# A graph attention layer on one core: one packed range per window, A's low half moved, statistics of x on ScalarE

## The edit

Three parts. The first chunk and the number of groups of a window are packed into one whole number (first chunk times 64 plus groups); VectorE loads this one value and takes the two apart in registers, where it loaded a first and a last chunk. TensorE loads the number of groups as before. The statistics of x move from VectorE's `bn_stats` (one per round, rounds 12 to 21) to ScalarE, which makes two passes over each tile of x: sums in rounds 8 to 12 and sums of squares of the differences from the mean in rounds 16 to 20, two tiles to a round. In the second stage the low half of A is made after the second product of the biases of a head instead of after the last, and GpSimd starts the next load of weights ahead of its sum over partitions and no longer waits for that sum (VectorE does, before it writes over the terms).

```diff
--- before.py
+++ after.py
@@ -45,6 +45,9 @@
 BLK_SHIFT = 17
 BLK_MUL = (1 << BLK_SHIFT) // SB + 1
 assert all((n * BLK_MUL) >> BLK_SHIFT == n // SB for n in range(N)) and N * BLK_MUL < 1 << 24
+
+PACK = 64
+assert CH // J < PACK and CH * PACK < 1 << 24
 CONSTS = 8
 
 HT_AT = 111104
@@ -153,7 +156,7 @@
     HI_AT[_n] = max(HI_AT[_n], HI_AT[_n - 1])
     LO_AT[_n] = max(LO_AT[_n], LO_AT[_n - 1] + (LOADS[_n][0] != KM))
 
-STATS_AT, VAR_AT, SCALE_AT, RELU_AT, BACK_AT = 12, 23, 26, 27, AT[("B", H - 2, KT - 1)] + 2
+SUMS_AT, MEAN_AT, SQUARES_AT, VAR_AT, SCALE_AT, RELU_AT, BACK_AT = 8, 14, 16, 22, 26, 27, AT[("B", H - 2, KT - 1)] + 2
 M0_AT = AT[("M", H - 1, KT - 1)] + 2
 
 
@@ -184,17 +187,16 @@
         bkq = sb("bkq", [P, H * KT], F32)
         bkq4 = sb("bkq4", [P, H], F32)
         tiny = sb("tiny", [P, 1], F32)
-        stats = sb("stats1", [P, NT, 6], F32)
-        mv = sb("mv1", [P, NT, 2], F32)
+        spent = sb("spent", [P, D], F32)
+        sums, negative_mean, squares = (sb(x, [P, NT], F32) for x in ("sums1", "negative_mean1", "squares1"))
         std, rstd, nmr = (sb(f"{x}1", [P, NT], F32) for x in ("std", "rstd", "nmr"))
         ends = sb("ends", [CB, TB, 2], F32)
         down, up = sb("down", [CB, TB], F32), sb("up", [CB, TB], F32)
         vals, rng = sb("vals", [CB, 2, NW], F32), sb("rng", [CB, 2, NW], F32)
         first_chunk, chunks = sb("first_chunk", [1, NW], F32), sb("chunks", [1, NW], F32)
         groups_i = sb("groups_i", [1, NW], I32)
-        to_last = sb("to_last", [1, NW], F32)
-
-        win_range = sb("win_range", [1, 3, NW], I32)
+
+        win_range = sb("win_range", [1, 2, NW], I32)
 
 
         logs = [sb(f"log_round{s}", [P, KW, SB], F32) for s in range(LOG_SLOTS)]
@@ -222,7 +224,7 @@
         pad_done, consts, tiny_done, zero_done = sem("pad_done"), sem("consts"), sem("tiny_done"), sem("zero_done")
         step_d, dw_done, gt_done, vals_done, rng_done = (sem("dve_step"), sem("dw_done"), sem("gt_done"),
                                                          sem("vals_done"), sem("rng_done"))
-        stats_done, var_done, std_done, norm_done = sem("stats_done"), sem("var_done"), sem("std_done"), sem("norm_done")
+        sums_done, mean_done, squares_done, var_done, std_done, norm_done = sem("sums_done"), sem("mean_done"), sem("squares_done"), sem("var_done"), sem("std_done"), sem("norm_done")
         h_done, gt_read = sem("h_done"), sem("gt_read")
         first_hi, first_q, first_lo, w_hi_done, w_lo_done, eye_added = (sem("first_hi"), sem("first_q"), sem("first_lo"), sem("w_hi_done"),
                                                                sem("w_lo_done"), sem("eye_added"))
@@ -360,6 +362,23 @@
                 if n >= HIS:
                     wait_last_use(act, n - HIS)
                 nc.scalar.copy(w_hi[n % HIS][:, :, :], raw[n % RAWS][:, :, :]).then_inc(w_hi_done, 1)
+
+            arrivals = {start: k for k, (start, end) in enumerate(X_PARTS + [(NT - 1, NT)])}
+
+            def sum_of_x(t):
+                if t in arrivals:
+                    act.wait_ge(x_in[arrivals[t]], 16)
+                if t:
+
+                    act.wait_ge(sums_done, t)
+                nc.scalar.activation(spent[:, :], xs[:, t, :], ACT.Identity, accum_out=sums[:, t:t + 1]).then_inc(sums_done, 1)
+
+            def sum_of_squares(t):
+                act.wait_ge(mean_done, 1)
+                if t:
+                    act.wait_ge(squares_done, t)
+                nc.scalar.activation(spent[:, :], xs[:, t, :], ACT.Square, bias=negative_mean[:, t:t + 1],
+                                     accum_out=squares[:, t:t + 1]).then_inc(squares_done, 1)
 
             def turned_hi(t):
 
@@ -422,6 +441,11 @@
                 for n, at in enumerate(HI_AT):
                     if at == r:
                         split_hi(n)
+                for t in range(NT):
+                    if r == SUMS_AT + t // 2:
+                        sum_of_x(t)
+                    if r == SQUARES_AT + t // 2:
+                        sum_of_squares(t)
                 if r == SCALE_AT - 1:
                     act.wait_ge(var_done, 1)
                     nc.scalar.activation(std[:, :], std[:, :], ACT.Sqrt).then_inc(std_done, 1)
@@ -546,23 +570,24 @@
             step(nc.vector.tensor_scalar(chunks[:, :], chunks[:, :], 1.0, float(J - 1), ALU.max, ALU.add))
 
             step(nc.vector.tensor_scalar(groups_i[:, :], chunks[:, :], float(DIV), None, ALU.mult))
-            step(nc.vector.tensor_scalar(win_range[:, 2, :], groups_i[:, :], DIV_SHIFT, None, ALU.arith_shift_right))
-            step(nc.vector.tensor_scalar(to_last[:, :], win_range[:, 2, :], float(J), float(1 - J), ALU.mult, ALU.add))
-            nc.vector.tensor_tensor(win_range[:, 1, :], to_last[:, :], first_chunk[:, :], ALU.add)
-            nc.vector.tensor_copy(win_range[:, 0, :], first_chunk[:, :]).then_inc(ranges_ready, 1)
+            step(nc.vector.tensor_scalar(win_range[:, 1, :], groups_i[:, :], DIV_SHIFT, None, ALU.arith_shift_right))
+            nc.vector.scalar_tensor_tensor(out=win_range[:, 0, :], in0=first_chunk[:, :], scalar=float(PACK),
+                                           in1=win_range[:, 1, :], op0=ALU.mult, op1=ALU.add).then_inc(ranges_ready, 1)
             dve.wait_ge(ranges_ready, 1)
             turns = [dve.alloc_register(f"dve_turn{k}") for k in range(SLOTS)]
             for turn in turns:
                 dve.reg_mov(turn, 1)
+            chunk_reg = dve.alloc_register("dve_chunk")
 
             def one_hots(w):
-                lo = dve.value_load(win_range[0:1, 0, w:w + 1], min_val=0, max_val=CH - 1)
-                end = dve.value_load(win_range[0:1, 1, w:w + 1], min_val=1, max_val=CH)
+                both = dve.value_load(win_range[0:1, 0, w:w + 1], min_val=1, max_val=CH * PACK - 1)
+                dve.reg_mov(chunk_reg, both // PACK)
                 dve.wait_ge(win_keys, w + 1)
                 slot, turn = w % SLOTS, turns[w % SLOTS]
                 keys = win_iota[:, w % WIN_SLOTS, :].rearrange("p (o c b) -> p o c b", o=1, b=2)
                 cols = iota_col[:, :].rearrange("p (o c b) -> p o c b", o=1, b=2)
-                with dve.Fori(lo, end, J) as chunk:
+                with dve.Fori(0, both % PACK):
+                    chunk = dve.snap(chunk_reg, min_val=0, max_val=CH - 1)
                     n = dve.snap(turn, min_val=1, max_val=MOST_GROUPS)
                     dve.wait_ge(hot_free[slot], n)
                     nc.vector.tensor_tensor(
@@ -578,26 +603,20 @@
                                                                ).broadcast_to([EP, J, SBP // 2, 2]),
                         ALU.is_equal).then_inc(hot_ready[slot], 1)
                     dve.reg_add(turn, turn, 1)
-
-            arrivals = {start: k for k, (start, end) in enumerate(X_PARTS + [(NT - 1, NT)])}
-
-            def sums_of_x(t):
-                if t in arrivals:
-                    dve.wait_ge(x_in[arrivals[t]], 16)
-                nc.vector.bn_stats(stats[:, t, :], xs[:, t, :]).then_inc(stats_done, 1)
+                    dve.reg_add(chunk_reg, chunk_reg, J)
+
+            def means():
+                dve.wait_ge(sums_done, NT)
+                nc.vector.tensor_scalar(negative_mean[:, :], sums[:, :], -1.0 / D, None, ALU.mult).then_inc(mean_done, 1)
 
             def variances():
-                dve.wait_ge(stats_done, NT)
-                for t in range(NT):
-                    last = nc.vector.bn_aggr(mv[:, t, :], stats[:, t, :])
-                step(last)
-                nc.vector.tensor_scalar(std[:, :], mv[:, :, 1], EPS, None, ALU.add).then_inc(var_done, 1)
+                dve.wait_ge(squares_done, NT)
+                nc.vector.tensor_scalar(std[:, :], squares[:, :], 1.0 / D, EPS, ALU.mult, ALU.add).then_inc(var_done, 1)
 
             def scales():
                 dve.wait_ge(std_done, 1)
                 step(nc.vector.reciprocal(rstd[:, :], std[:, :]))
-                nc.vector.scalar_tensor_tensor(out=nmr[:, :], in0=mv[:, :, 0], scalar=-1.0, in1=rstd[:, :],
-                                               op0=ALU.mult, op1=ALU.mult).then_inc(norm_done, 1)
+                nc.vector.tensor_tensor(nmr[:, :], negative_mean[:, :], rstd[:, :], ALU.mult).then_inc(norm_done, 1)
 
             for r in range(ROUNDS):
                 for k in range(KW):
@@ -608,8 +627,8 @@
                 for n, at in enumerate(LO_AT):
                     if at == r:
                         split_lo(n)
-                if STATS_AT <= r < STATS_AT + NT:
-                    sums_of_x(r - STATS_AT)
+                if r == MEAN_AT:
+                    means()
                 if r == VAR_AT:
                     variances()
                 if r == SCALE_AT + 1:
@@ -755,7 +774,7 @@
                                  skip_group_check=True)
                 for k in range(KW):
                     w = KW * r + k
-                    groups = pe.value_load(win_range[0:1, 2, w:w + 1], min_val=1, max_val=CH // J)
```

(25 more changed lines are left out.)

## The computation

```python
h = relu(layernorm(x))                       # x is 1250 x 512
q, k, v = h @ Wq + bq, h @ Wk + bk, h @ Wv + bv    # 4 heads of 512
alpha = (q[dst] * k[src]).sum(-1) / sqrt(512)      # 41250 edges, sorted by dst
attn = softmax of alpha over the edges of each dst
agg = segment_sum(attn * v[src], dst)
x_attn = agg + h @ Wskip + bskip
x_lin = x_attn @ Wlin + blin
g = x_lin + x_attn[:, :512]
out = x + gamma * (g - mean(g)) / sqrt(var(g) + 1e-5) + beta
```

## Baseline

| | |
|---|---|
| median of 3 runs | 1036.47 us (1035.23 to 1036.63) |
| profiled execution | 1037.78 us, its span 1036.0 us |
| TensorE busy (share of the span) | 1005.5 us (97%) |
| VectorE busy | 626.1 us (60%) |
| ScalarE busy | 316.3 us (31%) |
| GpSimd busy | 90.5 us (9%) |
| granted TensorE clock, mean | 0.991 |

### Profiler output for the unedited kernel

The page is one execution under the profiler, slowest core; times in us unless marked ns, Lnnn a source line. Parts: engine busy times, 40 slices in busy tenths (PEclk is TensorE's granted clock), DMA queues, the critical chain, the costliest instruction groups (busy, mean ns, idle before and its releaser), DMA issues.

```text
span 1036.0 us, 15085 instructions
## 1 busy us (share of the span) xinstructions
PE 1005.5 (97%) x5070; PEld 821.4 (79%) x5070; DVE 626.1 (60%) x1013; ACT 316.3 (31%) x448; POOL 90.5 (9%) x150
## 2 busy tenths in 40 slices
PE   8799989999899999999999999999999999999997
PEld 5587767778688888888888888888888888888886
DVE  6688876644745666665355554834555571466667
ACT  5443535413212222232222223322222232223342
POOL 1010100002400000010000000102000000050130
PEclk9899999999899999999999999999999999999999
DMA  8686643213404444431333324213333400343324
GB/s 302 212 265 201 217 144 120 79 52 122 147 27 150 140 149 144 156 122 41 91 101 100 92 87 126 85 58 106 100 100 89 111 0 0 126 123 100 100 80 145
DMA packets 79381, 122.06 MB, mean 118 GB/s; under 512 B 8623, under 2 KB 60073, under 8 KB 74726
## 3 DMA queue, kind: packets, MB, share of 16 engines
q1 hardware_dynamic: 53014, 87.71, 27.3%
q0 software_dynamic: 3136, 20.39, 5.4%
q10 hardware_dynamic: 23184, 13.38, 4.9%
HBM read 71.45 MB, written 23.78 MB: 92 GB/s over the span
## 4 chain that ended last, share of the span: by engine, by line
PE 75%; DVEq 9%; DVE 8%; issue 4%; DMA 2%; POOL 1%; SPq 1%; ACT 0%; ACTq 0%
PE wps L82 16%; PE wps L83 15%; PE wps L84 15%; PE sps L83 9%; PE sps L84 9%; PE sps L82 9%; DVEq L560 4%; DVEq L559 3%; DVE hot_col L574 2%; DVE w_lo L459 1%; DMA raw<-in_Wl 1%; DVE sps L1249 1%; DVEq L565 1%; DVE hot_key L568 1%; DMA w_again<-in_Wq 1%
## 5 line engine op out<-in xcount | busy, mean ns | idle before, releaser
L83 PE MATMUL sps<-hT_lo,qt_hi 128*128 128x512 f32 (+1 forms) x480 | 168.9, 352 | 0.0
L84 PE MATMUL sps<-hT_hi,qt_lo 128*128 128x512 f32 (+1 forms) x480 | 168.5, 351 | 0.0
L82 PE MATMUL sps<-hT_hi,qt_hi 128*128 128x512 f32 (+1 forms) x480 | 168.3, 351 | 0.0
L82 PE MATMUL wps<-g_hi,pt_hi 128*128 128x512 f32 (+1 forms) x400 | 158.3, 396 | 2.1 <-DVE pt_lo L1277 1.9
L83 PE MATMUL wps<-g_lo,pt_hi 128*128 128x512 f32 (+1 forms) x400 | 156.6, 391 | 0.0
L84 PE MATMUL wps<-g_hi,pt_lo 128*128 128x512 f32 (+1 forms) x400 | 156.1, 390 | 0.0
L1249 DVE CUSTOM_DVE_ANT_0 sps<-sps,logs_in 128x1250 f32<-128x1250 f32 x40 | 58.7, 1468 | 136.0 <-PE sps L84 116.2
L1142 ACT CAST pt_hi<-by_col 128x640 fp32r<-128x640 f32 x80 | 57.8, 727 | 178.9 <-DMA by_col<-blocks 151.5
L1261 DVE STREAM_TRANSPOSE blocks<-probs 128x640 f32<-128x640 f32 x80 | 101.8, 1303 | 14.1 <-ACT probs L1127 13.4
L82 PEld LDWEIGHTS sps<-hT_hi,qt_hi 128*128 128x128 f32 x480 | 90.6, 189 | 14.3
L83 PEld LDWEIGHTS sps<-hT_lo,qt_hi 128*128 128x128 f32 x480 | 90.7, 189 | 14.0
(11 more groups left out here) (240 smaller groups left out, 1539.9 us busy)
## 6 DMA issues: line engine op xcount, KB each, us to landing
logs_in<-log_counts SPq DMA_DIRECT2D x40, 625.0 KB, 3.8
by_col<-blocks SPq DMA_DIRECT2D x160, 80.0 KB, 2.3
by_col<-blocks ACTq DMA_DIRECT2D x160, 80.0 KB, 2.5
log_counts<-log_round SPq DMA_DIRECT2D x40, 157.0 KB, 3.1
log_counts<-logs_in SPq DMA_DIRECT2D x10, 625.0 KB, 3.3
raw<-in_Wv SPq DMA_DIRECT2D x4, 1024.0 KB, 7.0
raw<-in_Ws SPq DMA_DIRECT2D x4, 1024.0 KB, 6.2
M_all<-m_out SPq DMA_DIRECT2D x16, 256.0 KB, 4.6
```

The source lines that it names most:

```text
L82: nc.tensor.matmul(out, l_hi, r_hi, start=start, stop=False, skip_group_check=True)
L83: nc.tensor.matmul(out, l_hi, r_lo, start=False, stop=False, skip_group_check=True)
L84: return nc.tensor.matmul(out, l_lo, r_hi, start=False, stop=stop, skip_group_check=True)
```

## On the chip

New time over old: 0.9879, so faster.

The kernel after the change took 1024.17 us (1022.34 to 1024.36), beside 1036.55 us of the kernel before: ratio 0.9879, interval 0.9862 to 0.9896. The profiled execution has a span of 1022.5 us, 13.5 us less than before.

A forecast was written before the change was run, and what follows sets the result against it. TensorE, busy 97% of the span, was taken to bound the kernel. One-hot waits 9 us, clock 1 us and A's low half 3.9 us, less 0.5 us, gave 13.4 us saved, to 1023 us, range 1017 to 1030.

The forecast's parts named there:

- two of its terms: Counting stage: 9 us of waits and 1 us of clock won; second stage: the 3.9 us wait for A's low half gone.
- the gain of the first stage: Counting stage, 31 to 209 us: 9 us of TensorE's one-hot waits and 1 us of clock won, ScalarE costing 0 to 1.
- a gain of 3.9 us: Second stage: A's low half, ready near 261 us before TensorE asks at 269.7 us, removes its whole 3.9 us wait.
- the 0.3 to 0.4 us that were estimated: Counting stage: saving one range load per window shrinks the 0.79 us gap ahead of a one-hot pair by this much.
- some 14 us: VectorE, counting stage: range-load saving over the 40 windows with a gap, less a little for register arithmetic.
- 9 us of waits: Counting stage: 9 of TensorE's 12.5 us of one-hot waits go; the first windows' 3.8 us go only in part.
- 1 us of clock: Counting stage: filling TensorE's holes returns about 1 us of lowered clock (0.91 at 130 to 150 us).
- one sum of 20 us against 12.5 us of waits: Counting stage: range loads and ten 0.69 us statistics take some 20 us from VectorE; 9 us of TensorE's waits go.
- ScalarE's passes: Counting stage: 20 passes, 12 us over ten rounds, make banks free a little late, seldom too late; cost 0 to 1 us.
- the step that failed: Second stage: A's low half ready near 261 us, before TensorE asks at 269.7 us, so the whole 3.9 us goes.
- The rival named in the prediction: ScalarE's passes delay log and bank copies, register division eats the saved load: 12 us against 3.9, 1044 us; slower 0.03.

## Looking back

### Why the prediction was right in its total and wrong in two of its terms

The forecast was 1023 us and the time was 1024.17 us. That they agree is luck: the gain of the first stage was put at 9.5 us and was 16.3 us, and a gain of 3.9 us was forecast for the second stage, where 4.0 us were lost. The two errors, 6.8 and 7.9 us, nearly cancel. **The main cause of the measured gain is the packed range: alone it took the kernel from 1036.47 to 1020.25 us.** The second-stage part gives back about 4 us of it, and the statistics add nothing on top.

**The first stage: mechanism right, size off.** The prediction held that VectorE's second load of a range per window keeps the one-hots late, and that only TensorE's waits for them can be won. The gap ahead of a one-hot pair fell from 0.79 to 0.41 us, the 0.3 to 0.4 us that were estimated, and TensorE's waits for one-hots fell from 12.5 to 2.3 us. What the packed range takes from VectorE was put at some 14 us; with the packed range alone, VectorE's idle time ahead of one-hots that nothing in the profile explains fell by 21 us (36.3 us in 40 gaps to 15.3 us in 26).

The prediction counted 9 us of waits and 1 us of clock; the first stage became 16.3 us shorter (GpSimd's load of A, issued when TensorE has done the ten rows of the first product with A, stands at 225.89 instead of 242.15 us). Both terms were mis-sized. The waits were taken from the matmul rows, whose ends are modelled; the weight loads of the same matmuls waited 15.9 us before and 2.6 us after, 13.3 us less where the matmul rows show 10.2 us. And the granted clock came back in two stretches, at 31 to 50 us (0.85 to 0.91) and at 130 to 150 us (0.91 to 1.00); the shares of lost speed in these stretches, 0.15 x 19 + 0.09 x 20 = 4.7 us before and 0.09 x 19 = 1.7 us after, make 3 us at most instead of 1 us. That 13.3 and 3 us add up to just the 16.3 us is no proof of the division: in three more kernels with the same first stage the clock of 31 to 50 us was full, and their load of A stands at 224.95 to 225.78 us, only 0.1 to 0.9 us earlier than at a clock of 0.91. How the gain divides between waits and clock is not measured.

**The statistics: a gain alone, nothing on top.** The prediction put the VectorE time of both parts in one sum of 20 us against 12.5 us of waits. With the statistics alone on ScalarE the kernel took 1031.77 us, 4.7 us less. But with the packed range alone the first stage ends at the same time as with both (225.97 and 225.89 us), and packed range plus statistics without the second-stage part gave a ratio of 0.9844, beside 0.984 for the packed range. Once the range was packed, TensorE hardly waited for one-hots any more (2.2 us), and what is taken from VectorE then is slack.

**ScalarE's passes: right.** It was said that 20 passes, 12 us, come on ScalarE and cost 0 to 1 us. ScalarE's busy time rose by 13.6 us (316.3 to 329.9 us; a pass is 0.62 to 0.73 us and a read of the sum 0.19 us), in the stretch of 70 to 90 us from 8.96 to 16.81 us of 20, and TensorE was busy for the whole of that stretch. The only wait for ScalarE among those of its matmuls is 0.6 us for a row of the biases, which was 0.2 us before.

**The second stage: the step that failed.** The prediction said that A's low half would be ready near 261 us, ahead of TensorE's need at 269.7 us, and that the whole wait of 3.9 us would go. The half came early as forecast and its wait went; the step that failed is that nothing else would hold TensorE in its place. With the second-stage part alone the kernel was slower, 1041.05 us beside 1036.47 us (ratio 1.0044, 1.0028 to 1.006). The next thing that TensorE asks VectorE for, two rows of G later, is `w_r`, the terms of the biases, and a new wait of 8.2 to 8.3 us stood there: 8.2 - 3.9 = 4.3 us, near the 4.0 us by which the way from the load of A to the first scores became longer (53.8 to 57.8 us). All times of this table are us, and the first and last columns count from the load of A:

| kernel | `w_r` ready | wait for A's low half | wait for `w_r` | first scores |
|---|---|---|---|---|
| before | 39.3 | 3.9 | none | 53.8 |
| packed range alone | 38.6 | 3.2 | 2.1 | 54.0 |
| packed range and statistics, old second stage | 39.4 | 4.0 | 0.5 | 53.3 |
| whole change | 41.2 | none | 8.2 | 57.8 |
| whole change, small sum early | 36.4 | none | 3.4 | 52.8 |
| whole change, sum ahead of load | 36.8 | none | 3.8 | 53.1 |

The new wait has two causes.

1. *The terms of the biases were only just in time before.* They were ready at 281.4 us and TensorE's first matmul with them began at 282.1 us. TensorE came there late because it had waited 3.9 us for A's low half and had run at the lower clock behind it. In the whole change it comes there without a wait 33.1 us after the load of A (259.00 us). So with `w_r` as late as before, at 39.3 us, an estimated 6.2 us of wait stand there: most of the 8.2 us. The kernel with the packed range alone, with the old order in the second stage, shows the same: there the clock stayed full behind the wait for A's low half (1.00 at 256 to 261 us), TensorE came to `w_r` sooner, waited 2.1 us for it, and the first scores came no earlier. What bounds this part is VectorE's work up to `w_r`, which the change does not make less.
2. *The gap ahead of GpSimd's first sum.* The first sum over partitions in this stage has 7 to 8 us in front of it in which the profile shows nothing. Before, the sum began 1 us behind VectorE's product, after 10 us in which GpSimd waited for that product; if the gap was there, it was hidden. The change puts a load of weights in between, and that load waits for VectorE; so the 7 to 8 us began only when the product was ready. With a small extra sum 29 us earlier, the gap moved to that one (8.07 us, with no load ahead of it), the first sum of the biases followed the load at once, `w_r` came 4.8 us earlier (36.4 instead of 41.2 us), the wait fell from 8.2 to 3.4 us, and the kernel took 1018.43 us instead of 1024.17 us. With the sum put ahead of the load the wait fell to 3.8 us (1020.29 us). That the gap is the loading of the sum's code is an inference: the runs show that it goes with the first such sum of the stage, and not what is done in it. The Trainium skill, "GPSIMD Engine Reference", section "Instruction dispatch", says that the first call of a freshly loaded GpSimd kernel costs about 6 us for its code, with no instruction in the profile. The trace agrees in kind, and is longer: 7.5 us beside the traffic of a weight load and 8.1 us for the extra sum.

Both waits are followed by a lowered clock: before, the granted clock was 0.52 at 275 to 280 us behind the wait of 3.9 us; after, it was 0.50 at 265 to 270 us behind the wait of 8.2 us, the lower of the two levels (1.2 of 2.4 GHz), and matmuls of 512 columns began 0.43 us apart instead of 0.23 us. But before, this stretch lay ahead of `w_r` and overlapped with VectorE's work; with the wait moved it lies behind, where it costs time: from `w_r` to the first scores it is 14.5 us before, 16.6 us in the whole change and 16.4 us with the small sum early. That is why the small early sum, which brings `w_r` 2.9 us sooner than before, makes the whole way only 1.0 us shorter than before and not 3.9 us.

A smaller term runs through both orders: VectorE's instructions were longer where one of GpSimd's sums began beside them. One product of 0.49 us took 3.03 and 2.45 us in the whole change, and three chained ones of 2.33 us in all took 4.56 us with the small sum early. The Trainium skill, "SBUF — State Buffer", section "SBUF: two separate sides", says that GpSimd and some of VectorE's instructions need the same port pair, and that whichever starts first holds it for its whole instruction. The trace agrees in that VectorE's instruction is the one that becomes longer; it adds 2.0 to 2.5 us, less than the 3.2 us that the profile gives for the sum. No run took this term by itself, so its share in the wait is argued and not shown.

**The rival named in the prediction** (ScalarE's passes and the register arithmetic turn the gain into 1044 us) did not happen: the gap ahead of a one-hot pair shrank by 0.38 us with the arithmetic in it, and TensorE did not wait for ScalarE's copies.

### What to carry to other kernels

When a wait is taken out of the bounding engine's path, look for the next thing that it asks of the same helper, and how early that was ready: if it was ready only just in time, the wait moves there, as it did here from A's low half to the terms of the biases. An instruction put ahead of another on a queue takes its wait with it, and anything that the second one did unseen during that wait (here 7 to 8 us ahead of the first of GpSimd's sums) becomes visible; here a small call of the same routine earlier in the same stage took that time on itself, while one at 25 us did not. Two savings on a helper that is late need not add up: here the first one left so little of the wait that the second gave nothing more.

### What the runs showed of the hardware

- The first sum over partitions of the second stage had 7 to 8 us of idle time ahead of it that nothing in the profile explains (7.47, 7.62 and 8.07 us of "issue"), though the same kind of sum had run at 25 us. A later one that stands right behind a load follows it within 0.1 us.
- VectorE's load of a value into a register, less the arithmetic that took its place, is 0.38 us (gap 0.79 to 0.41 us). Of the 80 windows 40 had a gap of this kind before and 26 with the packed range alone.
- The wait of a matmul group reads 12.5 us in its matmuls and 15.9 us in its weight loads. The stage became 16.3 us shorter; the waits fell by 10.2 us in the matmuls and by 13.3 us in the weight loads.
